# A two-layer transformer in nine phases: engines meet at a phase's end without a drain of GpSimd

## The chip, the cores and the metric

The kernel runs on one core of a Trainium2 chip, in one launch. The metric is the device time of that launch in microseconds (us): the median of several runs. The core has five engines: TensorE (PE, with its weight loads PEld), VectorE (DVE), ScalarE (ACT), GpSimd (POOL) and SyncE (SP), which here issues most DMAs. Engines wait for each other only through semaphores.

## The reference

Sixteen sequences of 256 tokens with 128 features pass through two layers, each a feed-forward part, an attention part and the feed-forward part again. The feed-forward part of layer 0 holds an attention of its own (16 heads of 8) and a mixture of 8 experts of which each token takes one; the one of layer 1 is a gated mixture of 8 experts of which each token takes two, beside shared experts. The attention of layer 0 is causal, the one of layer 1 sees a window of 64. Cut to its skeleton:

```python
x = x + 0.5 * L0_ffn(layernorm(x))      # attention over all keys, then 1 of 8 experts
x = x + L0_attn(layernorm(x))           # causal, with a slope by position
x = x + 0.5 * L0_ffn(layernorm(x))
x = x + 0.5 * L1_ffn(layernorm(x))      # 2 of 8 experts by softmax, and shared experts
x = x + L1_attn(layernorm(x))           # a window of 64 keys
x = x + 0.5 * L1_ffn(layernorm(x))
```

All arithmetic is float32 in and out.

## The kernel before

The stream of tokens stays in SBUF as `c.X` (32 tiles of 128 tokens) through the whole program. The work is cut into a short loading part and nine phases, called in order by `macaron`: attention, experts, attention (causal, then over all keys, 32 sequences), experts, route, experts, band attention, experts, final. What one phase hands to the next besides `c.X` goes through device memory: `rows` holds tokens sorted by expert, `outs` the experts' results by token.

An attention phase (`attention_phase`, L817) takes one sequence after another through a software pipeline; the order of the work is written out by hand as one program per engine. At its end each sequence's tokens are routed: VectorE works out a slot for each token, and POOL scatters the tokens to `rows` by indirect DMA (`Route.scatter`, L702): 32 of them in an attention phase with one expert a token, 64 with two. The route phase (`route_phase`, L1470) does the routing alone, with 64 scatters. At a phase's end VectorE fills a table of which block of 128 rows belongs to which expert, and SP writes padding rows behind each expert's last one (`Table.pad`, L791) and waits for them.

An expert phase (`moe_phase`, L1599) goes through 39 or 71 routed blocks of 128 tokens (the last one through 32 shared blocks first). SP loads a block, TensorE turns it and multiplies twice, ScalarE and VectorE work between, VectorE copies the result to `y` (L1671), and POOL scatters it to `outs` by an indirect DMA (L1726), one a block.

In all three kinds POOL's own program ends with waits for the last of its transfers, those of the last blocks that share no later wait (L992 to L993, L1730 to L1731, and the same two lines in the route phase), and SP's ends with waits for its own.

What follows a meeting: in an attention or route phase SP fetches the first sequence's expert results from `outs` (L383), VectorE adds them and takes the statistics (L395 to L416), POOL works out one over the standard deviation (`rsqrt`, L436 to L437), VectorE normalises (L453, L1513), and TensorE starts with its transposes (L1383). In an expert phase SP reads the table and loads blocks, and POOL has nothing to do until the first block's result is there. In the final phase POOL does nothing.

Of the kernel before, what the change touches and what calls it, by code (L numbers as in the profile page):

```python
# [312 lines left out]
class Phase:  # L313
# [7 lines left out]
    def block(self):  # L321

        if self.stale:
            self.nc.clear_and_free_semaphores(self.stale)  # L325
        self.stale[:] = self.sems
        return self.ctx.enter_context(self.nc.Block())  # L327

    def semaphore(self, name):
        self.sems.append(self.nc.alloc_semaphore(f"{name}_{self.n}{self.part}"))  # L330
# [1633 lines left out]
```

## Time and profile before

| | |
|---|---|
| median of 3 runs | 2172.04 us (2168.77 to 2173.19) |
| profiled execution, its own time | 2172.64 us |
| span of the profile, first to last instruction | 2170.9 us |
| mean granted TensorE clock | 0.924 of full speed |
| busy: PE, PEld, DVE, ACT, POOL | 82%, 62%, 61%, 49%, 38% of the span |
| DMA: hardware queue of SP, software queue of POOL | 27.4%, 3.9% of 16 engines' span |

The profile is of one execution. Busy shares are means over nine phases with different limits, so they say little of what happens where phases join.
### The profile page before, as it was taken

Reading aid. Unit: us, or ns where it says so; the run is one execution under the profiler, and the core shown is the slowest. Engines: PE = TensorE matmul, PEld = TensorE weight load, DVE = VectorE, ACT = ScalarE, POOL = GpSimd, SP = SyncE. Lnnn points to the kernel's source line nnn. Section 1 sums busy time; section 2 is a strip of 40 time slices with the busy share of each in tenths; the row PEclk is TensorE's granted clock in tenths of the full one; section 3 lists DMA queues with packets and bytes.
Section 4 is the critical chain, followed back from the end, with each engine's and each line's share of the span. In section 5 each row is a group of like instructions: output and inputs, shape, how many; then the busy total and the mean of one; then the engine's idle time right before and its main releaser. Section 6 shows DMA issues by size and latency. Waiting matters only on the chain. (4 is left out here: it accounts for less than half of the span.)

```text
span 2170.9 us, 53199 instructions
## 1 busy us (share of the span) xinstructions
PE 1781.5 (82%) x19230; PEld 1346.1 (62%) x19256; DVE 1328.1 (61%) x4271; ACT 1064.5 (49%) x1898; POOL 814.8 (38%) x1124
## 2 busy tenths in 40 slices
PE   2788875948999988886879969994899994999993
PEld 1354445934666545543878869993355552999993
DVE  4799863226777789985228844443588885234444
ACT  1577762414666677765336634441455542234441
POOL 4455522423232345543336723332245544003331
PEclk8799997968999999998899989996899997999997
DMA  6455421234444334430224211113444431101114
GB/s 140 104 135 132 120 60 46 63 84 96 118 108 111 103 96 115 103 97 19 61 55 123 94 51 48 50 47 89 98 121 126 126 85 46 32 24 49 49 51 130
DMA packets 215881, 184.69 MB, mean 85 GB/s; under 512 B 25393, under 2 KB 190513, under 8 KB 215610
## 3 DMA queue, kind: packets, MB, share of 16 engines
q1 hardware_dynamic: 193144, 148.56, 27.4%
q0 software_dynamic: 13184, 27.42, 3.9%
q10 hardware_dynamic: 9298, 5.31, 0.8%
q8 instruction: 160, 2.62, 0.5%
q14 instruction: 95, 0.78, 0.1%
HBM read 98.71 MB, written 84.62 MB: 84 GB/s over the span
## 5 line engine op out<-in xcount | busy, mean ns | idle before, releaser
L1003 ACT ACTIVATE prob<-ps 128x1024 f32<-128x1024 f32 (+2 forms) x512 | 455.1, 889 | 317.3 <-PE ps L1322 315.1
L1144 DVE TENSOR_REDUCE m<-ps 128x4 f32<-128x1024 f32 (+1 forms) x384 | 417.2, 1086 | 127.0 <-PE ps L1302 123.6
L1726 POOL DMA_INDIRECT outs<-y,x_in x220 | 210.6, 957 | 506.2 <-DVE y L1671 505.6
L1758 PE MATMUL ps<-xT,ws 128*128 128x128 f32 x2896 | 363.5, 277 | 4.1 <-ACT xT L1692 2.0
L1758 PEld LDWEIGHTS ps<-xT,ws 128*128 128x128 f32 x2896 | 351.6, 194 | 3.4 <-issue 1.0
L1653 DVE TENSOR_TENSOR hidT<-sg,ps 128x512 f32<-128x512 f32 x174 | 119.6, 687 | 295.3 <-ACT sg L1680 295.3
L1774 PE MATMUL ps<-w,hidT 128*128 (+1 forms) x2016 | 267.0, 276 | 1.2 <-DVE hidT L1653 1.2
L1340 PE MATMUL ps<-prob,v 128*32 128x256 f32 (+4 forms) x4608 | 250.3, 337 | 0.3
L1774 PEld LDWEIGHTS ps<-w,hidT 128*128 128x128 f32 x2016 | 245.6, 192 | 1.7 <-issue 1.6
L1302 PE MATMUL ps<-k,q 48*128 48x256 bf16 (+2 forms) x2304 | 193.7, 258 | 56.3 <-DVE m L1144 45.5
L1680 ACT ACTIVATE sg<-ps 128x512 f32<-128x512 f32 x174 | 104.0, 598 | 272.4 <-PE ps L1758 272.4
L1322 PE MATMUL ps<-q,k 55*128 55x256 bf16 (+2 forms) x2304 | 186.9, 250 | 29.8 <-DMA q<-mT 20.8
L1302 PEld LDWEIGHTS ps<-k,q 48*128 48x128 bf16 (+1 forms) x2304 | 67.9, 96 | 187.1 <-DVE m L1144 91.2
L1340 PEld LDWEIGHTS ps<-prob,v 128*32 128x32 f32 x4608 | 124.8, 110 | 63.6 <-issue 23.3
L1322 PEld LDWEIGHTS ps<-q,k 55*128 55x128 bf16 x2304 | 82.6, 96 | 106.5 <-issue 36.5
L1284 PE MATMUL ps<-mask,idb 128*128 128x320 bf16 x512 | 117.7, 313 | 26.9 <-DVE m L1144 20.9
L1671 DVE COPY y<-ps 128x128 f32<-128x128 f32 x220 | 62.9, 286 | 119.2 <-PE ps L1778 116.9
L1766 PE MATMUL ps<-idf,x_in 128*128 128x128 f32 x252 | 70.4, 280 | 60.6 <-DMA x_in<-rows 60.6
L1660 DVE COPY ws<-w 128x512 f32 x220 | 91.9, 419 | 39.0 <-issue 27.6
L1139 DVE CUSTOM_DVE_ANT_0 masked<-ps,after 128x128 bf16<-128x128 f32 x256 | 63.9, 287 | 78.9 <-PE ps L1302 78.9
L702 POOL DMA_INDIRECT rows<-rows_6a,s_idx_6a x64 | 64.0, 999 | 93.0 <-DVE gates L682 78.3
L1685 ACT ACTIVATE hidT<-ps 128x512 f32<-128x512 f32 x78 | 46.6, 598 | 98.2 <-PE ps L1758 97.0
(300 smaller groups left out, 3108.7 us busy)
## 6 DMA issues: line engine op xcount, KB each, us to landing
parts<-part SPq DMA_DIRECT2D x128, 192.0 KB
q<-parts SPq DMA_DIRECT2D x128, 192.0 KB, 3.5
k<-parts SPq DMA_DIRECT2D x128, 192.0 KB, 4.5
parts<-part SPq DMA_DIRECT2D x128, 128.0 KB
x_in<-rows SPq DMA_DIRECT2D x220, 66.0 KB, 1.9
parts<-part SPq DMA_DIRECT2D x128, 64.0 KB
w<-in_w SPq DMA_DIRECT2D x16, 384.0 KB, 3.6
w<-in_w SPq DMA_DIRECT2D x16, 256.0 KB, 5.1
```

Source lines behind the costliest of these rows:

```text
L1003: nc.scalar.activation(prob[:, unit % 4, :, 0:width], second_ps[:, :, 0:width], ACT.Exp, scale=SCALE).then_inc(exp_done.sem, 1)
L1144: ins = nc.vector.reduce_max(m[:, :, :, u], first_ps[:, :, 0:kind.first_width].rearrange("p h (t k) -> p t h k", t=2), AX)
L1284: nc.tensor.matmul(ps[:, h, 0:kind.width], c.idb[:, :], c.mask[:, at:at + kind.width], start=True, stop=False)
L1302: ins = nc.tensor.matmul(first_ps[:, h, at:at + count], c.q[half, r, u, qt * P:(qt + 1) * P], c.k[half, r, u, lo:lo + count], start=kind.f ...
L1322: ins = nc.tensor.matmul(second_ps[:, h, at:at + count], c.k[half, r, u, kt * P:(kt + 1) * P], c.q[half, r, u, lo:lo + count], start=kind. ...
L1340: ins = nc.tensor.matmul(pv_ps[32 * h:32 * h + 32, to:to + count], c.v[:, g % VDEEP, kt, 4 * j + h, :], prob[:, (2 * j + h // 2) % 4, h % ...
L1653: nc.vector.tensor_tensor(hidT[:, (i + 1) % 2, :], sg[:, (i + 1) % 2, :], up_ps[(i + 1) % 2][1], ALU.mult).then_inc(hid_done.sem, 1)
L1660: nc.vector.tensor_copy(ws[:, b % 3, w, :], up_weights(expert, w, b)).then_inc(staged[w].sem, 1)
L1680: ins = nc.scalar.activation(sg[:, (i + 1) % 2, :], up_ps[(i + 1) % 2][0], ACT.Silu)
L1726: nc.gpsimd.indirect_dma_start(out=c.outs[:, :], out_offset=bass.IndirectOffsetOnAxis(ap=x_in[:, i % TURN, D:D + 1].bitcast(I32), axis=0), ...
L1758: ins = nc.tensor.matmul(up[w][:, f * P:(f + 1) * P], weights[:, f * P:(f + 1) * P], xT[:, (i + 1) % 4, :], start=bool(layer), stop=bool(l ...
L1774: ins = nc.tensor.matmul(y_ps[i % 2], hidT[:, i % 2, f * P:(f + 1) * P], c.w[:, bass.ds(e * stride + (ups * FF + f * D), D)], start=f == 0 ...
```

## The change

```diff
@@ -324,7 +324,7 @@
         if self.stale:
             self.nc.clear_and_free_semaphores(self.stale)
         self.stale[:] = self.sems
-        return self.ctx.enter_context(self.nc.Block())
+        return self.ctx.enter_context(self.nc.Block(no_gpsimd_drain=True))
```

## Rows read from the trace of the kernel before

**Rows 1.** Chain of waits that ended last, shares of the span by line.
```profile
by line: DVE X L1817 0.6%; ACTq L1804 0.2%; DMA A<-outs 0.2%; issue 0.0%; DVEq L1786 0.0%
```

**Rows 2.** POOL's DRAIN, ends of expert phases: ns min/median/max, first and last start us.
```profile
L1599 POOLq DRAIN  x1: 3240/3240/3240, 446.4 to 446.4; - x1
...
L1599 POOLq DRAIN  x1: 3230/3230/3230, 1130.5 to 1130.5; - x1
...
L1599 POOLq DRAIN  x1: 5843/5843/5843, 1476.6 to 1476.6; - x1
```

**Rows 3.** The last other engine's DRAIN: an expert phase, attentions one and three, route.
```profile
L1599 DVEq DRAIN  x1: 325/325/325, 1473.6 to 1473.6; - x1
...
L817 SPq DRAIN  x1: 7/7/7, 350.7 to 350.7; - x1
...
L817 SPq DRAIN  x1: 7/7/7, 1838.2 to 1838.2; - x1
...
L1470 SPq DRAIN  x1: 7/7/7, 1264.7 to 1264.7; - x1
```

**Rows 4.** POOL's DRAIN at the ends of first attention, band attention, route and final.
```profile
L817 POOLq DRAIN  x1: 2691/2691/2691, 346.2 to 346.2; - x1
...
L817 POOLq DRAIN  x1: 5287/5287/5287, 1837.3 to 1837.3; - x1
...
L1470 POOLq DRAIN  x1: 5287/5287/5287, 1262.4 to 1262.4; - x1
...
L1786 POOLq DRAIN  x1: 52/52/52, 2146.2 to 2146.2; - x1
```

**Rows 5.** Windows, POOL's DRAIN alone: length; PE, PEld, DVE, ACT, POOL busy; clock; DMA.
```profile
446.40:449.63 3.23, 0.00 (x0) 0.00 (x0) 0.00 (x0) 0.00 (x0) 0.00 (x0) 0.58 0.00 0
...
2139.73:2145.56 5.83, 0.00 (x0) 0.00 (x0) 0.00 (x0) 0.00 (x0) 0.00 (x0) 0.52 0.00 0
sum 25.47, PE 0.00 PEld 0.00 DVE 0.00 ACT 0.00 POOL 0.00; mean PE 0.00 PEld 0.00 DVE 0.00 ACT 0.00 POOL 0.00
```

**Rows 6.** Windows of whole phases, indirect transfers alone (L702, then L1726): POOL busy (count).
```profile
15.80:350.80 335.00, 32.76 (x32) 0.90 0.43 105
1482.60:1842.70 360.10, 63.95 (x64) 0.88 0.40 103
...
350.80:449.80 99.00, 37.44 (x39) 0.93 0.21 54
...
1267.87:1482.59 214.72, 67.99 (x71) 0.97 0.17 46
```

**Rows 7.** Semaphore steps of the meeting ahead of the band attention, as in Rows 2.
```profile
L1599 POOLq EVENT_SEMAPHORE  x2: 17/17/17, 1482.5 to 1482.6; - x2
...
L1599 PEldq EVENT_SEMAPHORE  x1: 51/51/51, 1482.6 to 1482.6; - x1
```

**Rows 8.** The clears of semaphores, all of the program, as in Rows 2.
```profile
L325 POOLq DRAIN  x13: 48/88/140, 350.9 to 2145.9; - x13
L325 POOLq EVENT_SEMAPHORE_RANGE_CLEAR  x13: 44/153/334, 351.0 to 2146.0; - x13
```

**Rows 9.** Timeline behind meetings: start us, us, engine line op out<-in xcount [idle before <-releaser].
```profile
454.68 0.22 POOL L436 TENSOR_SCALAR rs_2a<-mv_2a 128x2 f32<-128x2 f32 x1 [9.83 <-DVE mv_2a L416]
...
1138.34 0.22 POOL L436 TENSOR_SCALAR rs<-mv 128x2 f32<-128x2 f32 x1 [9.41 <-DVE mv L416]
...
1280.67 0.96 POOL L1726 DMA_INDIRECT outs<-y,x_in  x1 [20.11 <-DVE y L1671]
...
1487.65 0.22 POOL L436 TENSOR_SCALAR rs_6a<-mv_6a 128x2 f32<-128x2 f32 x1 [12.58 <-DVE mv_6a L416]
...
1488.72 0.60 DVE L453 TENSOR_SCALAR n_6a<-X,mv_6a,rs_6a 128x128 f32<-128x128 f32 x2 [1.16 <-POOL rs_6a L437]
...
1489.37 0.69 PE L1383 MATMUL ps<-idf,n_6a 128*128 128x128 f32 x2 [15.86 <-DVE n_6a L453]
```

**Rows 10.** Windows, ahead of the band attention: columns as in Rows 5.
```profile
1477.80:1483.30 5.50, 0.00 (x0) 0.00 (x0) 0.00 (x0) 0.00 (x0) 0.00 (x0) 0.50 0.00 0
```

## The prediction

> **What bounds the kernel now.** I first read the chain of waits. It covers only the last phase, about 1% of the span [rows 1]: it stops at the meeting of the engines before it, so it says nothing of what the nine meetings cost. The next view is therefore that of the meetings. 
>
> At the four ends of expert phases it is POOL's own DRAIN: 3.24, 3.23, 5.84 and, alike, 5.84 us [rows 2]. The last of the other engines there, VectorE, had begun its DRAIN about 3 us before POOL's [rows 2, 3]. At the end of the route phase and of the band attention SP comes second, and POOL's DRAIN outlasts it [rows 3, 4]. At the end of the first attention phase it is the other way round: POOL's DRAIN ends at 346.2 + 2.69 = 348.9 and SP arrives at 350.7 [rows 3, 4]; the second attention phase ends alike. At the final phase POOL's DRAIN takes 0.05 us, over 20 us ahead of the end [rows 4].
>
> The windows view of the six stretches in which POOL's DRAIN alone holds the meeting shows that nothing else happens there: no engine is busy and no DMA packet moves, over 25.47 us in all [rows 5]. This is the time at stake.
>
> **What the DRAIN is paid for.** Set its length against the indirect transfers that POOL issued in the phase [rows 2, 4, 6]: 32 transfers, 2.69 us; 39, 3.24; 64, 5.29; 71, 5.84; none, 0.05. From 39 to 71 that is (5.84 - 3.24)/32 = 81 ns a transfer, from 32 to 64 it is (5.29 - 2.69)/32 = 81 ns, and the rest is under 0.1 us. So POOL pays 81 ns for each transfer since its last DRAIN, landed or not: POOL's program awaits its last transfers before it reaches the DRAIN, and the DMA share in the stretch is 0.00 [rows 5]. I call this the settling.
>
> **Removed.** Nine DRAINs of POOL at the phase ends. Three of them gain nothing: the first two attention ends are covered by SP, and the final one costs 0.05 us. The other six:
> - ends of expert phases: 3.23 + 3.22 + 5.83 + 5.83 = 18.1 us;
> - route: POOL is done at 1262.4 + 5.29 = 1267.7, SP arrives at 1264.7, gain 3.05 us;
> - band attention: 1837.3 + 5.29 = 1842.6 against SP at 1838.2, gain 4.3 us.
>
> The sum is 25.5 us, as in the last row of [rows 5]. SP is late next at the latter two; at the expert ends it is POOL still, whose last act is then the wait for its last scatter.
>
> **Added.** The four other engines must report by a separate semaphore instruction, and POOL too. The trace has no such meeting. The nearest rows are the semaphore steps of today's: 17 ns on POOL, 51 ns on TensorE's queue, and about 0.15 us from the end of POOL's DRAIN (1476.6 + 5.84) to the release at 1482.6 [rows 2, 7]. From below, a crossing could save its 0.15; from above, the engines could report one after another, some 0.5 us more. For nine crossings that is -1.4 to +4.5 us. I take one more step of 51 ns each, 0.5 us in all, since the rows nearest to the new instruction are these single steps.
>
> **Moved.** POOL still has to clear the semaphores of the phase just ended, right after the release, and each clear starts with a DRAIN. Now those 13 DRAINs take 0.05 to 0.14 us, because the long one stands just before them [rows 8]. It is the same operation on the same engine, so I expect the first of them to do the settling: 2.7 to 5.8 us of POOL, but behind the release, with the other engines already at work. It costs only where POOL is needed before it is done. SP, the DMA queues and the other engines do not wait for the clear; queued behind it on POOL are the first rsqrt of an attention or route phase, for which VectorE and then TensorE wait, or the first scatter of an expert phase.
> - Second attention: released at 446.4 + 3.24 + 0.15 = 449.8, POOL first wanted at 454.68 [rows 9], 4.9 us later. Clear with settling: 3.24 + about 0.3 = 3.5. Covered with 1.4 us to spare.
> - Route: released at 1130.5 + 3.23 + 0.15 = 1133.9, wanted at 1138.34 [rows 9], 4.5 us against 3.5. Covered.
> - Band attention: released at 1482.6, wanted at 1487.65 [rows 7, 9], 5.05 us. Two clears with settling: 5.84 + about 0.4 = 6.25. POOL is 1.2 us late, VectorE's normalise at 1488.72 waits for it [rows 9], and the phase starts that much later. I charge all 1.2 us; the bounds are 0 and 1.2.
> - Expert phases: the one after route wants POOL at 1280.67 [rows 9], 12.8 us behind its release, against 5.7. Covered; without that cover it would delay the first scatter alone. In the final phase POOL does nothing.
>
> **The clock.** TensorE's idle stretch ahead of the band attention, 15.86 us [rows 9], shrinks by 4.6 to some 11. In that shorter stretch the granted clock has fallen already to 0.50, the 1.2 GHz level: from 1477.80 to 1483.30 TensorE does nothing and 0.50 is granted [rows 10]; the four other meetings with TensorE idle look alike. So the clock falls as before, and I cost this at nothing.
>
> **Sum.** 25.5 - 1.2 - 0.5 = 23.8 us off the profiled execution's 2172.64 us (span 2170.9), 2148.8. The median of the three runs, 2172.04, is 0.6 lower than that execution, so I forecast 2148.2 us, 1.1% less.
>
> **A rule against it.** The rows price POOL's DRAIN by what was issued before it, up to 5.84 us [rows 2]. The Trainium skill, VectorE: DVE Perf Modes, section The DRAIN you can't avoid, has DRAINs around a kernel at some 12 ns, constant, on all five engines. By it nine of them were worth 0.1 us and the sum would be 2171.9; by the rows it is 2148.2. The trace comes near that rule only where POOL had issued nothing, and there it shows 52 ns [rows 4].
>
> **Rivals.**
> 1. *The settling costs nothing anywhere* (the clear's DRAIN stays short, or the late POOL is caught up with in the band phase). For it: the clear's DRAINs are at most 0.14 us today [rows 8]. Against: they have never had anything to settle. Then 25.5 - 0.5 = 25.0 us are gained: 2147.0.
> 2. *No change.* The time on the DRAIN's row would be a completion that POOL has to wait for in any case, and without the DRAIN its wait before the release grows by as much. For it: POOL's transfers feed the next phase. Against: the length goes by count to within 0.1 us, and no packet moves meanwhile [rows 5]. That gives 2172.0. Against it stand also the rows of 3 to 6 us [rows 2, 4]. [...]
> 3. *Slower.* The settling comes back in the clear's DRAIN at a higher price x, since that DRAIN also resets the semaphores' range, and POOL becomes what starts the phases. With the margins above POOL is late by 39x - 4.6 at the second attention, 39x - 4.2 at route, 71x - 4.65 at the band attention and, for large x, 64x - 12.4 at the expert phase after route. The sum, 213x - 25.85, passes 25.0 at x = 0.24 us, three times today's 81 ns. At twice the price (0.162) 10.7 us are lost and 14.3 gained: 2157.7. At four times (0.325) it is 43.4 lost: 2190.4. For it: the clear's DRAIN is a longer one, up to 0.14 against 0.05 us [rows 4, 8]. Against: those 0.09 us do not grow with the transfers.
>
> **How the numbers follow.** The forecast gets 0.62, rival 1 gets 0.25, rival 2 gets 0.06, rival 3 gets 0.07, of which 0.04 below its break-even (still faster) and 0.03 beyond it. About 0.2%, 4.3 us, is what a measurement of this kernel can tell from no change. Faster: 0.62 + 0.25 + 0.04 = 0.91; same: 0.06; slower: 0.03. Forecast and rival 1 lie 1.2 us apart. Around them come the crossings (2148.2 - 1.9 = 2146.3 to 2148.2 + 4.0 = 2152.2), and the spread of the runs before, 2168.77 to 2173.19, some 2 us to each side. The range of 2144 to 2154 takes these in and leaves out rivals 2 and 3.
>
> **What would show it.** The listing of the phase-closing lines should have no POOL DRAIN. The clear's first DRAIN at each start should take 2.7 to 5.8 us, 81 ns a transfer, against 0.05 to 0.14 now. The first POOL step of the band attention should begin some 6.3 us behind the release, in the other two some 4.5 to 5. The six empty stretches should be gone and all phases otherwise as long as before. A wait of POOL ahead of the release that has grown by 3 to 6 us would prove the forecast wrong, and so would a clear's DRAIN of over 10 us.

## The result: nine meetings in 29 us instead of 55

The changed kernel took 2146.20 us (median of 4 runs, 2142.42 to 2148.54) beside 2172.61 us of the kernel before (4 runs, 2168.77 to 2175.12): a ratio of 0.9868, 95% interval 0.9845 to 0.9890. By the ratio that is 28.7 us less, by the interval 23.9 to 33.7. The profiled execution took 2142.42 us, its span is 2140.6 us instead of 2170.9. On the 2172.04 us that the prediction started from, the ratio gives 2143.4 us, 0.6 us under the range.

The first view after the change is the line that closes the expert phase ahead of the band attention, as in [rows 2, 3, 7]; the columns are the same.

```profile
L1599 POOLq EVENT_SEMAPHORE  x2: 17/17/17, 1461.0 to 1461.1; - x2
...
L1599 DVEq DRAIN  x1: 325/325/325, 1457.9 to 1457.9; - x1
L1599 POOLq COMPARE_BRANCH  x1: 33/33/33, 1460.8 to 1460.8; - x1
```

POOL has no DRAIN here any more. Its last wait for a scatter ends at 1460.8 and the release comes at 1461.1. Before, 5.84 us of DRAIN lay between the two. VectorE's own DRAIN is as long as it was.

At the ends of the route phase and of the band attention, SP is now last, as the prediction had it. The rows are those of L1470 and of L817, to be read against [rows 3, 4].

```profile
L1470 POOLq EVENT_SEMAPHORE  x2: 17/17/17, 1252.2 to 1252.2; - x2
...
L1470 POOLq COMPARE_BRANCH  x1: 33/33/33, 1249.8 to 1249.8; - x1
...
L1470 SPq DRAIN  x1: 7/7/7, 1252.1 to 1252.1; - x1
...
L817 POOLq COMPARE_BRANCH  x1: 33/33/33, 1817.6 to 1817.6; - x1
...
L817 SPq DRAIN  x1: 7/7/7, 1818.6 to 1818.6; - x1
```

The clears (compare [rows 8]) are what the prediction had wrong. The first clear behind each meeting should have lasted 2.7 to 5.8 us:

```profile
L325 POOLq DRAIN  x13: 41/82/141, 348.2 to 2115.9; - x13
L325 POOLq EVENT_SEMAPHORE_RANGE_CLEAR  x13: 44/153/334, 348.3 to 2116.0; - x13
```

They are as short as before. So nothing settles here, and POOL is free at once. The timeline behind the meetings (compare [rows 9]) shows when POOL takes its first step:

```profile
447.43 0.22 POOL L436 TENSOR_SCALAR rs_2a<-mv_2a 128x2 f32<-128x2 f32 x1 [6.55 <-DVE mv_2a L416]
...
1125.48 0.22 POOL L436 TENSOR_SCALAR rs<-mv 128x2 f32<-128x2 f32 x1 [5.49 <-DVE mv L416]
...
1466.01 0.22 POOL L436 TENSOR_SCALAR rs_6a<-mv_6a 128x2 f32<-128x2 f32 x1 [6.58 <-DVE mv_6a L416]
...
1467.73 0.69 PE L1383 MATMUL ps<-idf,n_6a 128*128 128x128 f32 x2 [9.86 <-DVE n_6a L453]
```

Ahead of the band attention POOL waits for VectorE's statistics, as before, and starts 4.9 us behind the release (1461.1). TensorE's idle stretch there is 9.86 us instead of 15.86.

Where the time went is best seen phase by phase. A meeting is taken here from the end of the last instruction of any engine but POOL to the release; the rest of a phase is its work. All times are in us, from the two traces.

| meeting at the end of | before | after | difference |
|---|---|---|---|
| attention over all keys | 4.3 | 4.5 | 0.2 |
| experts | 6.4 | 3.1 | -3.3 |
| causal and full attention | 4.3 | 4.4 | 0.0 |
| experts | 6.4 | 3.1 | -3.3 |
| route | 6.2 | 3.2 | -3.0 |
| experts | 8.8 | 2.9 | -5.9 |
| band attention | 7.5 | 3.1 | -4.4 |
| experts | 8.7 | 2.9 | -5.9 |
| final | 2.2 | 2.2 | 0.1 |
| all nine meetings | 54.7 | 29.3 | -25.4 |
| work of the nine phases | 2100.3 | 2095.5 | -4.8 |

The meetings lose 25.4 us, against 25.5 us in the sum. The other 4.8 us of the two profiles lie within phases, 2.9 of them in the first one, which is over before the first changed meeting. At the four ends of expert phases, where POOL comes last before and after, the loss is the DRAIN's length to within 0.03 us (3.26 and 5.87 against 3.24 and 5.84 us): the new meeting itself costs no more than the old one did behind its DRAIN.

### The profile page after: what moved, and what is told of

It reads as the page before. It is cut to its first block and busy times, and to the rows that moved or that the text cites. A ratio compares the mean times of both kernels' runs of the same rounds, so it can differ in the third digit from the quotient of the medians.

```text
span 2140.6 us, 53252 instructions
## 1 busy us (share of the span) xinstructions
PE 1779.0 (83%) x19256; PEld 1345.2 (63%) x19256; DVE 1329.4 (62%) x4271; ACT 1063.3 (50%) x1898; POOL 814.7 (38%) x1124
## 5 line engine op out<-in xcount | busy, mean ns | idle before, releaser
L1726 POOL DMA_INDIRECT outs<-y,x_in x220 | 210.8, 958 | 497.2 <-DVE y L1671 496.6
L702 POOL DMA_INDIRECT rows<-rows_6a,s_idx_6a x64 | 63.9, 999 | 93.5 <-DVE gates L682 78.8
```

Of the source, the lines that this page charges most:

```text
L1726: nc.gpsimd.indirect_dma_start(out=c.outs[:, :], out_offset=bass.IndirectOffsetOnAxis(ap=x_in[:, i % TURN, D:D + 1].bitcast(I32), axis=0), ...
```

## Experiments

Two things were open: why the clears settled nothing, and what the 4.8 us in the phases are.

**1. The changed kernel again, twice.** No edit.

> The changed kernel once more, in more rounds. Theory A (the gain is the six stretches at the meetings, 25.7 us between VectorE's last work and the release in the two profiles, and the other 4.6 us of the profiled difference are the ordinary scatter of the phases, since 2.7 of them lie in the first phase, ahead of the first changed meeting): 2146 to 2148 us, ratio 0.988. Theory B (the shorter meetings also shorten the phases themselves, about 4 us more): 2142 to 2143 us, ratio 0.986, and again 332 us for the first attention phase instead of 335.

> The changed kernel a third time. Theory A (the gain is the meetings' 25.4 us, the rest of the first comparison is scatter): ratio 0.988 within its interval. Theory B (the shorter meetings shorten the phases too, 28.7 us in all): 0.987 at most.

Measured: ratio 0.9894 (0.9876 to 0.9913), 2147.71 us beside 2170.29, and 0.9889 (0.9869 to 0.9909), 2149.54 beside 2173.74. That is 23.0 and 24.1 us on the 2172.04 us. Theory A holds in both: 25.4 us of 2172 is 0.9883, inside all three intervals, and 0.9868 lies below the intervals of the other two, below the third's by 0.0001 alone, so the third by itself hardly rules theory B out. The three profiles have meetings of 29.3, 29.9 and 30.1 us in all, while the work is 2095.5, 2096.5 and 2113.0 us. The first attention phase took 333.4 and 336.9 us, not 332 again. So some 3 of the 28.7 us are taken here as scatter.

**2. The kernel before, profiled again.** No edit.

> The kernel before, profiled once more, to see how far its phases scatter by themselves. Theory A (the phases outside the meetings scatter alike before and after): meetings of 54.7 us in all as in the first profile, within 0.5 us, and a first attention phase between 332 and 335.5 us, as in the five profiles with short meetings. Theory B (short meetings also shorten the phases): 335 us again, and the sum of the phases' work at or above the 2100.3 us of the first profile.

Measured: 2169.01 us; meetings of 54.8 us; first attention phase 334.7 us; work of 2096.6 us. That is 3.7 us less work than in the first profile of the same code, and within 1.1 us of the changed kernel's first. The work and the meetings speak for theory A; the 334.7 us fit either theory. The scatter is mostly that of the second attention phase. The windows view of this stretch, release to release, for three changed kernels (the one with the expert ends alone, the first changed one, the third) shows it; the columns are length, busy time of PE, PEld, DVE, ACT and POOL, granted clock, DMA share and GB/s.

```profile
442.80:1024.10 581.30, 476.09 (x6400) 290.33 (x6400) 431.76 (x1407) 351.39 (x544) 215.47 (x336) 0.93 0.38 98
```

```profile
442.50:1027.30 584.80, 477.32 (x6400) 291.79 (x6400) 431.59 (x1407) 351.46 (x544) 215.50 (x336) 0.93 0.38 97
```

```profile
448.60:1045.20 596.60, 487.65 (x6400) 297.19 (x6400) 432.41 (x1407) 352.39 (x544) 215.37 (x336) 0.92 0.38 95
```

It is the same work: VectorE, ScalarE and POOL are busy for the same time within 1 us. The length goes from 581 to 597 us, TensorE's busy time by 11.6 us, and the granted clock from 0.93 to 0.92.

**3. Only the ends of expert phases changed.**

```diff
-        return self.ctx.enter_context(self.nc.Block(no_gpsimd_drain=True))
+        return self.ctx.enter_context(self.nc.Block(no_gpsimd_drain=self.n in (1, 3, 5, 7)))
```

> GpSimd's DRAIN is dropped at the four ends of expert phases alone and kept at attention, route and final ends. Theory A (each meeting gives its own share, account settled at the next plain DRAIN): 18.1 us less than before minus what a longer account costs at the kept ones: behind 39 + 32 = 71 transfers 5.8 us at the second attention end (covered by SP up to 4.3 us: 1.5 us lost), behind 39 + 64 = 103 transfers 8.4 us at route's (3.1 lost) and behind 71 + 64 = 135 transfers 11.0 us at the band's (5.7 lost), so 8 us gained, 2164. The final DRAIN, behind 71, takes 5.8 us and is covered. Theory B (the clears settle the account at no cost): 18.1 us gained, 2154.

Measured: 2151.09 us, ratio 0.9923 (0.9902 to 0.9944), that is 16.7 us less. The meetings lose 18.4 us (54.7 to 36.3). Theory B. The kept DRAINs show it without any scatter. These are the rows of L817, of L1470 and of L1786:

```profile
L817 POOLq DRAIN  x3: 2683/2691/5287, 343.8 to 1816.8; - x3
...
L1470 POOLq DRAIN  x1: 5287/5287/5287, 1246.7 to 1246.7; - x1
...
L1786 POOLq DRAIN  x1: 52/52/52, 2118.1 to 2118.1; - x1
```

They are those of [rows 4]: each pays for its own phase alone, 32 or 64 transfers, although 39 or 71 before it were never drained. The two of 2.7 us are covered by SP as they were: those meetings take 4.4 and 4.3 us.

**4. The final DRAIN alone kept.**

```diff
+        return self.ctx.enter_context(self.nc.Block(no_gpsimd_drain=self.n != 8))
```

> GpSimd's DRAIN is kept at the final meeting alone, behind 412 indirect transfers (32 + 39 + 32 + 39 + 64 + 71 + 64 + 71). Theory A (the price goes by all transfers since the last plain DRAIN): 412 x 81 ns = 33.5 us from the start of the final phase, which ends 24.8 us after its release; the end comes about 9 us later, 2155 us. Theory B (the clears' DRAINs have settled the account): 0.05 us and the time of the changed kernel, 2146. Theory C (the price counts transfers still held in a queue of some size): between these, with the number held to be read from the DRAIN's length.

Measured: the listing of L1786 has

```profile
L1786 POOLq DRAIN  x1: 48/48/48, 2127.4 to 2127.4; - x1
```

and the time 2147.83 us, ratio 0.9897 (0.9880 to 0.9914). Behind 412 transfers without a plain DRAIN, 48 ns. Theory B.

**5. A plain DRAIN behind the clears.** It stands behind the release, in the place where the prediction expected POOL to be busy.

```diff
         self.stale[:] = self.sems
+        self.nc.gpsimd.drain()
```

> A plain DRAIN on GpSimd right behind each clear, after the release. Theory A (a plain DRAIN pays 81 ns for each indirect transfer since the last plain DRAIN, and the clears' DRAINs do not settle): these DRAINs take 2.7, 3.2, 2.7, 3.2, 5.3, 5.8, 5.3 and 5.8 us, GpSimd is free 6.3 us behind the release ahead of the band attention and 1.2 us late there, and the kernel is 1.2 us slower than the changed one, 2147 to 2148. Theory B (the clears' DRAINs have settled the account at no cost): they take 0.05 us and the time is that of the changed kernel.

Measured: in the listing of the new line all nine are short (the first one has no transfers before it in any case),

```profile
L327 POOLq DRAIN  x9: 40/41/48, 15.9 to 2126.9; - x9
```

at 2152.05 us, ratio 0.9913 (0.9895 to 0.9931). The listing speaks for theory B. The median is 4.3 us above that of the changed kernel beside it (run 1, second comparison), which nine DRAINs of 0.04 us do not explain. The profiled execution, 2153.28 us, has meetings of 30.1 us and 2105.5 us of work, 587.7 of them in the second attention phase, which takes 580 to 592 us of work in the three profiles of the changed kernel. So scatter would fit, and the intervals of this run and of the second and third comparison overlap, but what the 4.3 us are is not shown.

**6. The same DRAIN ahead of the clears.** This and run 5 are the decisive pair: the only difference is which of the two comes first.

```diff
+        self.nc.gpsimd.drain()
         if self.stale:
             self.nc.clear_and_free_semaphores(self.stale)
```

> As the run with a DRAIN behind the clears, but with the plain DRAIN ahead of the clears, again behind the release. Theory A (any plain DRAIN settles at 81 ns for each transfer since the last DRAIN; a clear's DRAIN wipes the account at no cost): these DRAINs take 2.7, 3.2, 2.7, 3.2, 5.3, 5.8, 5.3 and 5.8 us, GpSimd's first step ahead of the band attention begins 6.3 us behind the release instead of 4.95, and the kernel is 1.2 us slower than the changed one. Theory B (the settling belongs to a DRAIN in the meeting alone): 0.05 us each and the time of the changed kernel.

Measured: 2147.88 us, ratio 0.9878 (0.9850 to 0.9906). The listing has the new DRAINs (L324), the one ahead of the band attention alone, the clears behind (L326) and the release ahead of the band attention (L1600):

```profile
L324 POOLq DRAIN  x9: 41/3240/5843, 15.9 to 2127.5; - x9
...
L324 POOLq DRAIN  x1: 5843/5843/5843, 1472.5 to 1472.5; - x1
...
L326 POOLq DRAIN  x13: 48/88/140, 355.8 to 2133.5; - x13
...
L1600 POOLq EVENT_SEMAPHORE  x2: 17/17/17, 1472.4 to 1472.4; - x2
```

The timeline has POOL's first steps of the route phase and of the band attention, and TensorE's first step of the latter:

```profile
1136.57 0.22 POOL L437 TENSOR_SCALAR rs<-mv 128x2 f32<-128x2 f32 x1 [5.49 <-DVE mv L417]
...
1478.92 0.22 POOL L437 TENSOR_SCALAR rs_6a<-mv_6a 128x2 f32<-128x2 f32 x1 [8.10 <-DMA outs<-y,x_in]
...
1480.64 0.69 PE L1384 MATMUL ps<-idf,n_6a 128*128 128x128 f32 x2 [11.38 <-DVE n_6a L454]
```

Theory A. The full price is back, up to 5.84 us, behind the release. So it is not the meeting that settles: a DRAIN right behind it pays in full if it stands ahead of the clear, and 0.04 us if it stands behind. What lies between is the clear. POOL's first step of the band attention begins 6.5 us behind the release instead of 4.9, and its wait no longer ends with VectorE's statistics; at the route phase it still does, with the same 5.49 us of idle time. The margins of the prediction were right. At the band attention TensorE starts 8.2 us behind the release instead of 6.6. The phase's work, though, is 355.0 us against 354.6 in each of the three profiles of the changed kernel, so that the late start is paid in full at the phase's end is not shown, and it can't be told in the total, whose interval is 12 us wide.

**7. More transfers for a DRAIN to pay.** The kernel before, with

```diff
                     in_=y[:, (i - shared) % 4, :], in_offset=None).then_inc(y_out[(i - shared) % 4].sem, 16)
+                nc.gpsimd.indirect_dma_start(
+                    out=c.copy[:, :],
+                    out_offset=bass.IndirectOffsetOnAxis(ap=x_in[0:HALF, i % TURN, D:D + 1].bitcast(I32), axis=0),
+                    in_=y[0:HALF, (i - shared) % 4, :], in_offset=None).then_inc(y_out[(i - shared) % 4].sem, 16)
```

> The kernel before, with a second indirect transfer behind each scatter of an expert phase: the first 64 rows of the result, to a table that nobody reads. Theory A (the DRAIN is paid by the transfer): 78 and 142 transfers, DRAINs of 6.4 and 11.6 us. Theory B (by the row, 0.64 ns each): 39 and 71 times 192 rows, 4.8 and 8.7 us. Attention and route ends keep 2.7 and 5.3 us. The time rises by the longer DRAINs, 18.1 us by A and 7.4 by B, if GpSimd, now busy 1.9 us a block, keeps up with blocks of 2.3 us and more.

Measured, at 2213.89 us (one run); the listing of the line that closes the expert phases, one row for each of its four ends:

```profile
L1600 POOLq DRAIN  x1: 6425/6425/6425, 461.1 to 461.1; - x1
...
L1600 POOLq DRAIN  x1: 6415/6415/6415, 1168.6 to 1168.6; - x1
...
L1600 POOLq DRAIN  x1: 1678/1678/1678, 1520.3 to 1520.3; - x1
...
L1600 POOLq DRAIN  x1: 1678/1678/1678, 2185.1 to 2185.1; - x1
```

Behind 78 transfers it is 6.4 us, theory A: the price is by the transfer, not by the row (4.8). Behind 142 it is 1.68 us, which neither theory has. That is what some 20 transfers pay ((1.68 - 0.05)/0.081), as though the count began anew some 122 transfers into the phase. POOL did not keep up with the blocks in the phases of 39, which took 102.3 and 99.1 us of work instead of 92.6 and 91.3, so the total says nothing.

**8. A version that beats both.** With POOL's DRAINs gone, four of the nine meetings wait for SP's padding writes, which it issues one after another. They are shared with ScalarE, which is idle by then; SP still waits for all eight.

```diff
-    def pad(self, nc, sp, t):
+    def pad(self, nc, sp, t, first=0, engine=mybir.EngineType.SP):
...
-        for e in range(EXPERTS):
+        for e in range(first, EXPERTS, 2):
...
+            blocks_of.pad(nc, act, t, 1, mybir.EngineType.Activation)
```

> The changed kernel, with the eight padding writes at the ends of attention and route phases shared between SP and ScalarE, four each. SP is last at these four meetings, behind eight writes of some 0.65 us. Theory A (the writes' issue holds the meeting): SP arrives 2.6 us earlier, of which all counts at the first two attention ends, 2.2 us at route's and 0.95 at the band's, where GpSimd is next: 8 us less than the changed kernel, 2138. Theory B (ScalarE needs as long for its register loads, or the last write's landing holds the meeting): under 2 us less.

> The padding writes shared between SP and ScalarE, beside the changed kernel on the same chip. Theory A (the 7.8 us that the meetings lost in the first profile of it are the gain): 7 to 9 us less than the changed kernel, ratio to the kernel before 0.984 to 0.985. Theory B (given back in the phases, whose ScalarE and SP do other work at the end): under 4 us less.

Measured: 2138.90 us, ratio to the kernel before 0.9838 (0.9816 to 0.9859), and 2139.76 us, 0.9841 (0.9818 to 0.9863), beside 0.9889 and 2149.54 us for the changed kernel on the same chip: 9.8 us less. The meetings take 21.5 us in both profiles, against 29.3 to 30.1. The four concerned are 2.3, 2.1, 1.3 and 1.7 us long in the first, 4.5, 4.4, 3.2 and 3.1 in the changed kernel's first profile, 7.8 us less in all. The rows of L791 in it show the writes of both engines side by side:

```profile
L791 ACTq DMA_DIRECT2D rows<-in_pads x16: 524/527/672, 341.0 to 1814.8; - x16
...
L791 SPq DMA_DIRECT2D rows<-in_pads x16: 517/574/684, 341.1 to 1815.7; - x16
```

Theory A in both, with a gain over the changed kernel a little above its 7 to 9 us in the second.

## Why the prediction was right and where it was wrong

**What bounds the meetings** was right. POOL's DRAIN was the last to end at six of nine, nothing hid behind it, and with it gone the meetings of the three profiles are 24.6 to 25.4 us shorter, where the sum had 25.5. The three covered ends gave nothing, as said (run 3 shows the first two with the DRAIN kept). SP and POOL's own last wait were late next, where they were expected.

**What the DRAIN is paid for** was right within the kernel's range, 81 ns a transfer, and run 7 carried it to 78. It fails at 142 transfers in one phase, which this kernel doesn't reach, and the clear's DRAIN pays none of it, with 32 to 71 transfers since the last DRAIN.

**Added** had 0.5 us for nine meetings, by a guess of 51 ns each. At the four expert ends it was nothing to within 0.03 us. At the ends where SP comes last it can't be told: those meetings differ by up to 0.4 us between profiles of the same kernel.

**Moved** is the step that failed: "It is the same operation on the same engine, so I expect the first of them to do the settling". It does not. The clear's DRAIN takes 0.04 to 0.14 us and leaves nothing to settle behind it (runs 3 to 5). Nor were the clears' DRAINs short "because the long one stands just before them": they are as short with the long one gone. The prediction names a difference between the two DRAINs itself, under rival 3 (the clear's also resets the semaphores' range); whether that is the reason is not shown. The 1.2 us charged to the band attention were not paid: POOL starts 4.9 us behind the release, when its input is there. Run 6 makes POOL late as the step had worked it out, 6.5 us behind the release against 6.3 forecast, and TensorE with it; that the whole phase then ends later, as the charge assumed, is not shown.

It was rival 1 that came, with its 25.0 us at the meetings. Rival 2 fell, since POOL's wait ahead of the release has not grown (its last wait ends 2.9 us behind the start of VectorE's DRAIN in both traces), and rival 3 with the clears. The totals can't tell rival 1 from the forecast, 1.2 us away, with intervals of 8 to 10 us; the rows do. That the second and third comparison come close to the forecast's 23.8 us is therefore no support for this step.

**The clock** fell as before in the stretch that the prediction went by: in the changed profile TensorE's idle stretch ahead of the band attention still ends at the lower level (0.50 granted, 1.2 GHz). It is 9.86 us long instead of the forecast's 11, for want of POOL's delay. The windows view of that stretch, columns as in [rows 5], reads

```profile
1461.98:1467.70 5.72, 0.00 (x0) 0.00 (x0) 2.57 (x10) 0.00 (x0) 0.94 (x2) 0.50 0.32 95
```

**The range** was too narrow at its lower end. It allowed 2 us to each side for the spread of the runs, taken from three of them. The first comparison came out 0.6 us below it: of its 28.7 us, 25.4 are the meetings, and some 3 would be what the same code gains or loses from one set of runs to the next. The second and third comparison would put the kernel at 2149.0 and 2147.9 us on the same start, inside it. Two terms that put the forecast on the slow side did the rest: the 1.2 us of the clears, which were not paid, and most of the 0.5 us of the new meetings. Without the 1.2 us a range as wide would have begun at 2142.8, below the 2143.4 us.

**The rule against it** was carried too far in the prediction. The Trainium skill (VectorE: DVE Perf Modes, The DRAIN you can't avoid) gives its 12 ns for the DRAINs before and after a kernel, and those at the meetings stand within it. For POOL the runs show 0.04 to 0.05 us where no indirect transfer had been issued, or where a clear came in between, and 1.7 to 6.4 us otherwise.

## What to carry to other kernels

Where phases meet, list the closing line's instructions of every engine: here a sequencer's DRAIN was busy time in no share and did not stand on the chain of waits, and still it was the one that all waited for. What is at stake is the time from the second to the last arrival, not the length of the DRAIN; two of the nine here were 2.7 us long and worth nothing. No run here drops the DRAIN in a kernel whose POOL does not await its own transfers. With the last arrival gone, look at once at the next one: sharing SP's padding writes gave 8 us more at four of the same meetings.

## What the runs showed that was not expected

A clear of semaphores, whose DRAIN takes 0.04 to 0.14 us, makes the next plain DRAIN of POOL cost 0.04 us where it would cost 2.7 to 5.8 us without the clear (runs 5 and 6). Which of the two parts of a clear does it, and why, was not tried.

Behind 142 transfers in one phase a DRAIN takes 1.68 us, less than behind 32 (run 7). A count that begins anew some 122 transfers in would fit; it was not tested further.

The same second attention phase takes 581 to 597 us in profiles of kernels that do not differ in it, with the granted clock at 0.93 to 0.92. The first attention phase doesn't follow the clock: 332.3 us at 0.90 in the changed kernel's first profile, 336.9 us at 0.95 in its third. What sets it is open.

The work of the band attention is 354.6 us in each of the three profiles of the changed kernel and 352.6 and 352.8 us in the two of the kernel before. The other profiles with POOL's DRAIN dropped ahead of it have 352.9 to 356.3 us. So this phase may give back some 2 us of what the meetings gain; whether it does is not shown.
